# Two graph-convolution sums and the first propagation step over a list of 44 live columns

## The edit

Both 196-column gathers, of `t_gcn` and of `t_x1`, go. For an edge that is not live, its term is computed in place from the rows that are there (`ZL`, `hasnot`, `alone`). For the live edges, GpSimd gathers 44 columns of the table, VectorE sums them by destination along the list (`live_sums`), and GpSimd scatters the 44 columns of sums to a cleared table of all slots (`t_add1`, `t_add2`), which SyncE loads whole. The product with W2 is made before the gather, so that `t_gcn` has rows of 32. The propagation rows of sources (`t_x2`) come from the chunk loop. `dense(1)` moves behind the propagation, the 16 rounds of `tie` move to between the steps of the live list, and `placed` and the search for the last edges move into the rounds of propagation over the second list.

```diff
-            store_local(t_gcn, HID)
-            store_rows(front(t_gcn), G16, 1)
-            dense_open(1)
-            dense_part(1)
-
+            store_rows(t_gcn.rearrange("(p t) w -> p t w", t=COLS), B[:, :, :], 1)
             sp.wait_ge(S["sorted_done"], 1)
             sp.dma_start(cpay[:, :, :], live_rows.rearrange("(p t) c -> p t c", t=COLS)).then_inc(S["reloaded"], 16)
             sp.wait_ge(S["live_counted"], 1)
             groups = sp.value_load(groups_i[0:1, 0:1], min_val=1, max_val=len(LEVELS[0]))
-            store_local(t_x1, F)
-            store_rows(front(t_x1), B[:, :, :], 2)
             store_local(t_x2, F)
-            store_rows(t_prop.rearrange("(p t) w -> p t w", t=COLS), G[:, :, :], 3)
-            sp.wait_ge(S["rows_ready"], 4)
+
+            def sums_back(table, k):
+                sp.wait_ge(S["sums_added"], k)
+                sp.dma_start(G[:, :, :], front(table)).then_inc(S["sums_loaded"], 16)
+
+            sums_back(t_add1, 1)
+            store_rows(front(t_x1), XD[:, :, 0:F], 2)
+            sp.wait_ge(S["rows_ready"], 3)
             sp.dma_start(t_own.rearrange("(p t) w -> p t w", t=COLS), XS).then_inc(S["own_stored"], 16)
-
             sp.wait_ge(S["fin_ready"], 1)
             sp.dma_start(front(t_fin), B[:, :, :]).then_inc(S["fin_stored"], 16)
+            sums_back(t_add2, 2)
+            store_rows(t_prop.rearrange("(p t) w -> p t w", t=COLS), G[:, :, :], 4)
...
+            sp.wait_ge(S["x2_spread"], 1)
+            dense_open(1)
+            dense_part(1)
+            sp.wait_ge(S["sums_added"], 3)
+            sp.dma_start(cpay[:, :, :], t_slast.rearrange("(p t) c -> p t c", t=COLS)).then_inc(S["sums_loaded"], 16)
             sp.wait_ge(S["pair_ready"], 1)
...
-            pool.wait_ge(S["lookup_ready"], 1)
-            pool.wait_ge(S["local_stored"], 16 * CHUNKS)
-            pool.wait_ge(S["rows_stored"], 16)
-            pool.wait_ge(S["own_kept"], 1)
-            gather(t_gcn, idx_q, lambda t: G16[:, t, :], 3 * per)
-            pool.wait_ge(S["local_stored"], 32 * CHUNKS)
-            pool.wait_ge(S["rows_stored"], 32)
             pool.wait_ge(S["live_counted"], 1)
-            pool.wait_ge(S["dense_stored"], 16 * dense0[2])
-            gather(t_x1, idx_q, lambda t: G[:, t, :], 4 * per)
...
+            def add_sums(table, k):
+
+                def add(c):
+                    for t in range(*columns_of(LEVELS[0], c)):
+                        pool.indirect_dma_start(table, offs(t, idx_cu), G[:, t, :], None, bounds_check=SLOTS - 1, oob_is_err=False).then_inc(live_chunk[c], 16)
+                pool.wait_ge(S["add_ready"], k)
+                nest(pool, groups, 0, add, after=landed(live_chunk, 0, 2 * k))
+                pool.sem_inc(S["sums_added"], 1)
+
+            pool.wait_ge(S["list_kept"], 1)
+            pool.wait_ge(S["rows_stored"], 16)
+            gather_level(t_gcn, idx_cq, lambda t: G[:, t, :], groups, 0)
+            add_sums(t_add1, 1)
+            pool.wait_ge(S["rows_stored"], 32)
+            gather_level(t_x1, idx_cq, lambda t: G[:, t, :], groups, 0)
+            add_sums(t_add2, 2)
             pool.wait_ge(S["own_stored"], 16)
             pool.wait_ge(S["fin_ready"], 1)
             gather_level(t_own, idx_cd, lambda t: XS[:, t, :], groups, 0)
+            pool.wait_ge(S["rows_stored"], 48)
+            gather_level(t_prop, idx_cq, lambda t: G[:, t, :], groups, 0)
...
                 TT(G16[:, at, :], y16, bc(inv[:, GCN_S, at], HID), ALU.mult)
-                TT(gS[:, :, HID:2 * HID], y16, bt(b1r[:, :], CHUNK), ALU.add)
-                D()
-                if c > 0:
-                    v.wait_ge(S["local_stored"], c * 16)
-                TS(gS[:, :, 0:HID], gS[:, :, HID:2 * HID], 0.0, None, ALU.max)
+                TT(ZL[:, at, :], y16, bt(b1r[:, :], CHUNK), ALU.add)
+                D()
+                TS(ZL[:, at, :], ZL[:, at, :], 0.0, None, ALU.max)
                 scan("d", c, G16, V, HID)
-                signal("local_ready")
...
-            signal("rows_ready")
-            v.wait_ge(S["local_stored"], 16 * CHUNKS)
-            dense(1)
-            v.wait_ge(S["rows_stored"], 16)
-
-            v.tensor_copy(Z16, G16)
-            D()
-            signal("own_kept")
+            D()
+
             def listed(a0, a1):
...
+            for c in range(CHUNKS):
+                at = slice(c * CHUNK, (c + 1) * CHUNK)
+                v.tensor_copy(hc16, G16[:, at, :])
+                signal("h_ready")
+                search((hi_s, lo_s), (hi_t, lo_t), c * 8, c * 8 + 8)
+                v.wait_ge(S["y_ready"], c + (y0["zw"] + 1))
+                v.tensor_copy(B[:, at, :].rearrange("p (b t) f -> p b t f", b=2), y32)
+                D()
+            signal("rows_ready")
+            search((hi_s, lo_s), (hi_t, lo_t), CHUNKS * 8, TIED)
             listed(0, TIED)
...
+            def live_sums(landed, scale):
+
+
+                def group(c):
+                    a0, a1 = columns_of(LEVELS[0], c)
+                    for t0, t1 in pieces_of(LEVELS[0], c):
+                        n = t1 - t0
+                        lines = [t[:, 0:F * n] for t in (hT, hc, junk)]
+                        rows_f, sums_f, mask_f = (t.rearrange("p (f t) -> p f t", t=n) for t in lines)
+                        v.tensor_copy(mask_f, within_c[:, t0:t1].unsqueeze(1).to_broadcast([P, F, n]))
+                        if t0 == a0 and landed is not None:
+                            v.wait_ge(live_chunk[c], landed * 16 * (a1 - a0))
+                        rows = G[:, t0:t1, :].rearrange("p t f -> p f t")
+                        if scale is None:
+                            v.tensor_copy(rows_f, rows)
+                        else:
+                            STT(rows_f, rows, 0.0, scale[:, t0:t1].unsqueeze(1).to_broadcast([P, F, n]), ALU.max, ALU.mult)
+                        D()
+                        if t0 > 0:
+                            STT(rows_f[:, :, 0], last_q, same_c[:, t0:t0 + 1], rows_f[:, :, 0], ALU.mult, ALU.add)
+                            D()
+                        v.tensor_tensor_scan(lines[1], lines[2], lines[0], 0.0, ALU.mult, ALU.add)
+                        D()
+                        v.tensor_copy(G[:, t0:t1, :], sums_f.rearrange("p f t -> p t f"))
+                        v.tensor_copy(last_q, sums_f[:, :, n - 1])
+                        D()
+                nest(v, groups, 0, group)
+                ask()
+                v.tensor_copy(carry[:, :], psY[:, 0:F])
+                D()
+
+                def part(j):
+                    a0, a1 = columns_of(PART_LEVELS[0], j)
+                    for t0 in range(a0, a1, CHUNK):
+                        t1 = min(t0 + CHUNK, a1)
+                        first = hT[:, 0:(t1 - t0) * F].rearrange("p (t f) -> p t f", f=F)
+                        TT(first, bc(head_c[:, t0:t1], F), bt(carry[:, :], t1 - t0), ALU.mult)
+                        D()
+                        TT(G[:, t0:t1, :], G[:, t0:t1, :], first, ALU.add)
+                        D()
+                parts(v, groups, 0, part)
+                signal("add_ready")
+
...
+            def scan_line(c, last):
+
                 if c > 0:
-                    STT(rows[:, :, 0], last_c[:, 0:width], seg["d", "same"][:, first], rows[:, :, 0], ALU.mult, ALU.add)
+                    STT(flat[:, :, 0], last, seg["d", "same"][:, c * CHUNK:c * CHUNK + 1], flat[:, :, 0], ALU.mult, ALU.add)
                     D()
-                v.tensor_tensor_scan(line, mask, line, 0.0, ALU.mult, ALU.add)
-                D()
-                v.tensor_copy(last_c[:, 0:width], rows[:, :, CHUNK - 1])
-
-            line16, line32 = lane[:, 0:HID * CHUNK], lane[:, 0:F * CHUNK]
-            flat16, flat32 = (line.rearrange("p (f t) -> p f t", t=CHUNK) for line in (line16, line32))
-            mask16, mask32 = hc[:, HID * CHUNK:2 * HID * CHUNK], hT[:, :]
-            v.tensor_copy(within_d[:, :], seg["d", "same"][:, :])
-            D()
-            v.memset(within_d[:, 0::CHUNK], 0.0)
-            D()
+                v.tensor_tensor_scan(line, mask32, line, 0.0, ALU.mult, ALU.add)
+                D()
+                v.tensor_copy(last, flat[:, :, CHUNK - 1])
+
+            def first_sums(c):
+
+                scan_line(c, last64[:, F:2 * F])
+                v.tensor_copy(XS[:, c * CHUNK:(c + 1) * CHUNK, 0:F], flat.rearrange("p f t -> p t f"))
+                D()
+
+            halves = lambda t: t.rearrange("p (b t) f -> p b t f", b=2)
+            v.wait_ge(S["rows_stored"], 16)
             for c in range(CHUNKS):
-                tie(c, c % 2, c == 0)
-                mask_flat(c, mask16)
-                v.wait_ge(S["cols_ready"], c + (col0["g"] + 1))
-                v.tensor_copy(hc16, G16[:, ds(c * CHUNK, CHUNK), :])
+                at = slice(c * CHUNK, (c + 1) * CHUNK)
+                v.tensor_copy(hc16, ZL[:, at, :])
                 signal("h_ready")
```

(246 more changed lines are left out.)

256 lines of the change are left out of this document (120 added, 136 removed).

## The computation

```python
src = randint(0, 100000, 25000); dst = sort(randint(0, 100000, 25000))
h = relu(layernorm(x))                       # x: 100000 x 32
x = x + gcn(gcn-with-relu(h, W1, b1), W2, b2)
#   gcn: out = D^-1/2 (A+I) D^-1/2 (h @ W) + b, 32 -> 16 -> 32 features
h = relu(layernorm(x))
x = x + appnp(h)                             # 10 steps:
#   f = 0.9 * dst_norm * segment_sum((f * src_norm)[src], dst) + 0.1 * h
h = relu(layernorm(x)); x = x + spline_conv(h, edge_attr_2)
h = relu(layernorm(x)); x = x + attention_over(h, src, dst)
```

## Baseline

| | us |
|---|---|
| time, median of 3 | 3419.71 |
| the profiled execution's own time | 3429.47 |
| its span | 3427.7 |
| busy: GpSimd (POOL) | 2409.6 |
| busy: VectorE (DVE) | 1958.7 |
| busy: TensorE matmul (PE) | 974.9 |
| VectorE busy in the stretch 680 to 740 us, in `dense(1)` | 50.3 |
| VectorE busy in the stretch 1060 to 1320 us, with the `t_x1` gather | 153.0 |
| GpSimd busy in the stretch 1060 to 1320 us | 203.6 |
| GpSimd busy in the stretch 1340 to 1380 us | 0 |

### One profiled run, no edit

The page is one execution under the profiler, slowest core; times in us unless marked ns, Lnnn a source line. Parts: engine busy times, 40 slices in busy tenths (PEclk is TensorE's granted clock), DMA queues, the critical chain, the costliest instruction groups (busy, mean ns, idle before and its releaser), DMA issues.

```text
span 3427.7 us, 21197 instructions
## 1 busy us (share of the span) xinstructions
PE 974.9 (28%) x4012; PEld 635.3 (19%) x4012; DVE 1958.7 (57%) x4084; ACT 318.2 (9%) x580; POOL 2409.6 (70%) x2248
## 2 busy tenths in 40 slices
PE   8936223134450222200000006653330032123300
PEld 2215222122230111000000005542330032111100
DVE  9958555783347557856122528886884243277710
ACT  4002100011110111000000002221110000000000
POOL 7777770477745774676566677777778777777776
PEclk9965555555655655555555555556775555555655
DMA  7252110110001010300011202221003100000000
GB/s 260 80 198 62 37 22 10 36 35 18 17 20 45 23 23 23 124 14 18 24 19 19 83 23 67 73 67 54 12 11 56 38 12 12 12 11 11 11 10 10
DMA packets 161771, 145.90 MB, mean 43 GB/s; under 512 B 104857, under 2 KB 145891, under 8 KB 160214
## 3 DMA queue, kind: packets, MB, share of 16 engines
q1 hardware_dynamic: 90134, 111.72, 9.7%
q0 software_dynamic: 71488, 32.78, 5.6%
HBM read 56.56 MB, written 88.71 MB: 42 GB/s over the span
## 4 chain that ended last, share of the span: by engine, by line
POOL 53%; issue 22%; DVE 12%; PE 5%; DMA 4%; DVEq 3%; ACT 1%; POOLq 1%; SPq 0%
POOL arena L981 24%; POOL arena L1025 7%; POOL out_dram L1112 6%; POOL t_pair L1116 6%; POOL out_dram L1135 6%; POOL t_source_last L1060 2%; POOL live_rows L998 2%; PE products L806 1%; DVE arena L1359 1%; DMA arena<-in_x_dram 1%; POOL second_rows L1053 1%; DVE arena L1358 1%; DVEq L1147 1%; PE turned L798 1%; DVEq L1150 1%
## 5 line engine op out<-in xcount | busy, mean ns | idle before, releaser
L981 POOL DMA_INDIRECT arena<-t_x,dst_rows_early x392 | 448.1, 1143 | 179.8 <-issue 119.1
L1112 POOL DMA_INDIRECT out_dram<-arena,out_dst_i x196 | 218.1, 1113 | 68.1 <-issue 61.5
L1116 POOL DMA_INDIRECT t_pair<-arena,place_i x196 | 210.2, 1072 | 72.6 <-issue 62.2
L798 PE MATMUL turned<-identity,staged 128*128 128x128 f32 (+1 forms) x302 | 77.1, 428 | 607.1 <-DVEq L1150 606.3
L1135 POOL DMA_INDIRECT out_dram<-arena,index_i x196 | 200.0, 1021 | 64.0 <-issue 62.1
L981 POOL DMA_INDIRECT arena<-node_rows,src_i x196 | 199.9, 1020 | 61.6 <-issue 59.4
L981 POOL DMA_INDIRECT arena<-t_x,src_i x196 | 199.0, 1015 | 59.7 <-issue 59.7
L981 POOL DMA_INDIRECT arena<-t_gcn,dst_rows_early x196 | 196.2, 1001 | 61.8 <-issue 61.8
L981 POOL DMA_INDIRECT dst_rows_early<-in_x_dram,place_i x196 | 196.8, 1004 | 60.4 <-issue 59.4
L998 POOL DMA_INDIRECT live_rows<-dst_rows_early,index_i x64 | 82.0, 1281 | 134.0 <-issue 134.0
L1238 DVE TENSOR_REDUCE mean<-arena 128x28 f32 (+1 forms) x49 | 53.1, 1084 | 215.3 <-POOLq L984 139.6
(11 more groups left out here) (557 smaller groups left out, 3568.9 us busy)
## 6 DMA issues: line engine op xcount, KB each, us to landing
node_rows<-arena SPq DMA_DIRECT2D x2, 7056.0 KB, 28.8
arena<-in_x_dram SPq DMA_DIRECT2D x28, 448.0 KB, 3.4
out_dram<-arena SPq DMA_DIRECT2D x28, 448.0 KB, 2.5
t_x<-arena SPq DMA_DIRECT2D x4, 3136.0 KB, 17.1
t_own<-arena SPq DMA_DIRECT2D x2, 3528.0 KB, 11.5
staged<-in_x_dram SPq DMA_DIRECT2D x14, 448.0 KB
t_second<-arena SPq DMA_DIRECT2D x2, 3136.0 KB
t_x<-staged SPq DMA_DIRECT2D x14, 448.0 KB, 2.5
```

What stands on the lines that cost most here:

```text
L798: i = nc.tensor.transpose(psT[0:gw, g * P:g * P + n], hc[0:n, g * gw:(g + 1) * gw], ident[0:n, 0:n])
L981: pool.indirect_dma_start(cols(t), None, table, offs(t, i)).then_inc(chunk_sem[c], 16)
L1112: pool.indirect_dma_start(out, offs(t, idx_outd), B[:, t, :], None, bounds_check=N - 1, oob_is_err=False).then_inc(scat, 16)
L1116: pool.indirect_dma_start(t_pair, offs(t, idx_pos), XD[:, t, :], None, bounds_check=SLOTS - 1, oob_is_err=False).then_inc(S["pair_scattere ...
```

## A guess before measuring

GpSimd, with two 196-column gathers, was taken as the bound, VectorE to follow. 140 us won by the t_prop store, less costs given back, plus 25 returned, made about 130 us less: 3290 us, between 3240 and 3350.

## Timing with the edit

New time over old: 0.9516, so faster.

The changed kernel took 3256.4 us against 3422.1 us before: a ratio of 0.9516, 95% interval 0.9502 to 0.9530, so 166 us less. The profiled execution after has a span of 3255.7 us, 172.0 less than the one before.

What follows compares the result with a forecast made beforehand.

Steps and rivals of the forecast that it cites:

- The price of the new passes: On GpSimd: four passes of 44 columns at 58 us each, the price of the 44-column scatter, 232 us in all.
- the waits of GpSimd for the two tables: Before the change: the two 196-column gathers follow one another on GpSimd with only short waits for VectorE; no size given.
- VectorE takes the bound over.: After the change VectorE bounds the kernel instead of GpSimd; if GpSimd stayed the bound, 283 us would go.
- The store of t_x1 starts near 1035, hardly earlier.: Seven chunk rounds of about 26 us, live sum 30, whole-table operations 50: store near 1035 us, before the change 1046.
- From the store of t_x1 to that of t_prop 200 us.: Gather 58, live sum 40, scatter 58, load 12, two operations 14: t_prop store near 1235 instead of 1377, 140 us.
- Eleven tie rounds run exposed for about 115 us, GpSimd hides most.: Eleven tie rounds, each 3.4 us waiting and 7 work, exposed about 115 us, mostly hidden by two GpSimd passes.
- Two more tie rounds cost 20, and moving the last-edge search out gives 25 back.: Two further tie rounds cost 20 us; taking the last-edge search out of the live step returns 25 us.
- a pass over t_own: The list of 44 may come first from t_own, hiding one more GpSimd pass; no size given.
- The last three rounds and `placed` about 15.: The last three tie rounds and `placed`, inside the propagation rounds, cost about 15 us.
- dense(1) adds 10 to 20.: dense(1), about 67 us, placed where VectorE waited 58.2 us, adds 10 to 20 us.

## Afterwards

### Why the prediction was right, and where its terms were off

The forecast was 3290 us within 3240 to 3350; measured were 3256.4, in the range and 34 us below its centre. The direction and the mechanism held; three terms were clearly mis-sized. By the trace the store of t_x1 came 46 us earlier than forecast, the stage behind it took 27 us more than forecast, and the stage from the store of t_prop to the second list took 28 us less. That the total fell inside the range is in part luck: without the second of the three it would have been near 3229, below the range.

**The main cause.** Two gathers of 196 columns each (a column is one indirect transfer of 128 edges) stood in GpSimd's queue one behind the other, and the steps behind them waited. The change replaces them by four passes of 44. With 147 columns put back behind the first short gather alone the kernel took 3401.8 us, and behind the second alone 3414.8: either one takes back 145 or 158 of the 166 us won. If the two add up (an estimate, they were not run together), the length of the gathers was worth some 303 us in the changed kernel, and the change pays about 137 of it back in scatters, loads and exposed VectorE work. That the gain came from moving the four dense tiles away is refuted: moved alone in the old kernel they made it 9 us slower. The moves of the tie rounds and of the last-edge search were not run alone; by the traces they ran mostly beside GpSimd's passes, before and after.

The price of the new passes was set too low: they took 290 us (237.3 busy, 52.4 between the instructions), not 232. And the waits of GpSimd for the two tables, which the prediction called short, were 60.6 us ahead of the second gather and 51.2 ahead of the next pass.

**"VectorE takes the bound over."** Right for the first of the two stages, up to the store of t_x1. The changed trace shows no wait of VectorE for the first sums, and GpSimd waited 94.8 us for the table, 72 of them for VectorE and 23 for the store. With 147 more columns VectorE waited 148.6 us and the stage became 149.0 us longer. It was wrong for the second stage, where GpSimd stays the bound: VectorE waited 62.8 us for the sums, and 158.6 us more when 147 columns were added. The prediction's own sum put the scatter and the load in a row there, with VectorE waiting, but the sentence did not say so.

**"The store of t_x1 starts near 1035, hardly earlier."** This term failed most: it started at 989.1 us, 57 earlier than before instead of 11. A round of the chunk loop (seven rounds of VectorE over 28 columns each) mostly took 23.4 to 23.7 us, not 26, the live sum in it about 25 instead of 30, and the table operations behind it about 48, near the 50 assumed. That is half of the miss. The other half is the start of the loop: counted back from 1035, the forecast's terms put it at 773 us, and it began at 748.6, as soon as the 44-column list had come and been prepared. The forecast names no start of its own.

**"From the store of t_x1 to that of t_prop 200 us."** It was 227.2 (330.9 before). The forecast's listed terms, 58 + 40 + 58 + 12 + 14, add up to 182; the store, which the gather has to wait for, is not among them. In the trace the same steps took 23 for the store, 59 for the gather, 32 for the live sum, 87 for the scatter, and 26 until the next store. The store took 22.9 us, as it left from rows of 32 numbers that lay 36 apart; with it alone changed to rows side by side it took 8.8. And the second scatter cost 74.0 + 13.1 us rather than 58, which is the largest miss of this stage. The scatter's first five instructions last six to nine microseconds each, as GpSimd's order of time in the changed kernel shows (start, length, what):

```profile
1103.18 6.87 POOL L1058 DMA_INDIRECT t_first_sums<-arena,dst_rows_early  x1 [31.82 <-DVEq L1177]
1110.36 6.45 POOL L1058 DMA_INDIRECT t_first_sums<-arena,dst_rows_early  x1 [0.30 <-issue]
1117.11 6.44 POOL L1058 DMA_INDIRECT t_first_sums<-arena,dst_rows_early  x1 [0.30 <-issue]
1123.86 6.46 POOL L1058 DMA_INDIRECT t_first_sums<-arena,dst_rows_early  x1 [0.30 <-issue]
1130.62 9.46 POOL L1058 DMA_INDIRECT t_first_sums<-arena,dst_rows_early  x1 [0.30 <-issue]
1140.39 0.99 POOL L1058 DMA_INDIRECT t_first_sums<-arena,dst_rows_early  x1 [0.30 <-issue]
```

VectorE in the same stretch:

```profile
1102.47 6.69 DVE L2003 TENSOR_TENSOR arena<-head_d,dst_rows_early 128x6272 f32<-128x6272 f32 x1 [0.39 <-issue]
1109.24 6.69 DVE L2005 TENSOR_TENSOR arena<-arena 128x6272 f32<-128x6272 f32 x1
1116.00 6.69 DVE L2007 TENSOR_TENSOR arena<-arena,dst_rows_early 128x6272 f32<-128x6272 f32 x1
1122.77 6.69 DVE L2009 SCALAR_TENSOR_TENSOR arena<-arena 128x6272 f32<-128x6272 f32 x1
...
1129.72 6.68 DVE L2012 TENSOR_TENSOR arena<-arena 128x6272 f32<-128x6272 f32 x1
1136.54 3.43 DVE L2014 COPY arena<-arena 128x6272 f32<-128x6272 f32 x1
```

Each of the first four scatter instructions ends within 1 us after a long operation of VectorE, the fifth only after two of them, and as soon as the copy is over, at 1140 us, they take 0.98 us again. With 147 columns put in ahead of it, so that it came when VectorE was idle, the same scatter took 43.3 us. So the forecast lacked about 30 us of contention in the scatter, and the live sum, at 32 us instead of 40, gave 8 back.

**"Eleven tie rounds run exposed for about 115 us, GpSimd hides most."** Right: they ran from about 1216 to 1330 us, 10.4 each, beside two passes of GpSimd, which then waited 17 us.

**"Two more tie rounds cost 20, and moving the last-edge search out gives 25 back."** Neither shows. Ahead of the second list GpSimd waited 16.6 us for VectorE, and 16.4 before the change; at the earlier step of that stage it had waited 2.0 us. So the search had been hidden beside GpSimd's passes before, and so are the two rounds now. The stage became 33.4 us shorter for two other reasons. The pass over t_prop took 43.5 us instead of 71.0, as an unbroken row of VectorE operations no longer ran beside it, which the forecast did not have. And a pass over t_own now started 23.0 us ahead of the store of t_prop, which the forecast named as possible, without a figure. This is read from the two traces; no run isolates it.

**"The last three rounds and `placed` about 15."** 13.5, if all that these stages lost is put down to them: 6.8 us from the scatter of the second list to the first store of the rounds over it, and 6.7 from there to the scatter of the last edges. The forecast's listed terms, with the eleven rounds fully hidden, add up to 140 + 25 - 20 - 15 - 15 = 115 us of gain and not to the 130 written; the pass over t_own has no figure in it.

**"dense(1) adds 10 to 20."** 16.0 in the trace: the four dense tiles, about 67 us, were put into a wait of 58.2. Where they had stood they would have cost more after the change: with them put back the changed kernel took 3284.7 us, 28 more. Before the change the old place was nearly free, which is why the same move alone made the old kernel 9 us slower.

### What to carry to other kernels

A long indirect gather is worth shortening by a list of the rows that really differ, but its gain can be told only after asking which engine takes over in each stage: here VectorE did in one and not in the next. Work that was free beside a long wait of another engine stops being free when that wait is cut, and has to move to the next wait; compare its length with that of the wait. A step that was hidden gives nothing back when it is moved. Put transfers that GpSimd issues where VectorE is not in long two-input operations, and store from tiles whose rows lie side by side.

### What the runs showed of the hardware

An instruction that scatters 128 rows took GpSimd 0.98 us with VectorE idle, 1.37 us on average beside the chunk loop, and 6.4 to 6.9 us beside operations of 6272 elements a partition with two inputs, each about as long as the operation. Gathers that met such operations took 6.3 to 6.5 us too, against 0.94. The Trainium skill, "GPSIMD Engine Reference", section "Specifications", states that GpSimd shares its SBUF interfaces with VectorE, with contention for instructions with two SBUF inputs or in a two-port mode. The trace agrees for the first kind: the five VectorE instructions above of 6.68 and 6.69 us have two inputs, and scatters of 0.98 us grew to 6.4 and more beside them. The copy, of one input, took 3.43 us for as many elements, and the scatter beside it ended only after it; the trace does not name its mode.

A store of 3.2 MB from rows of 128 B, 144 B apart, ran at about 150 GB/s and landed after 22.9 us; the same from rows side by side ran at 423 GB/s and landed after 8.8 us. The Trainium skill, "DMA: Bandwidth & Descriptors", section "Why small descriptors are slow (HBM only)", states a fixed overhead for each packet and descriptor in traffic with HBM. The traces agree in direction: 25,227 packets in the stretch against 561.
